# Shares of the second sequence formed by token groups, expert gates applied ahead of the scatter, and the experts' rows read back in whole token groups

### What is the reference?

```python
# layer 0, slots: every token gives shares (alpha) to its 8 best slots of 64
topk_vals, topk_idx = jax.lax.top_k(route_logits, 8)
topk_w = jax.nn.softmax(topk_vals, axis=-1)
alpha = (one_hot(topk_idx, 64) * topk_w[..., None]).sum(axis=-2)
slot_input = jnp.einsum('bts,btd->bsd', alpha, x)
denom = alpha.sum(axis=1) + 1e-08
si = slot_input / denom[..., None]
...
out = jnp.einsum('bts,bsd->btd', alpha, slot_values)

# layer 1, experts: every token goes to its 2 best experts of 8
probs = jax.nn.softmax(_ln(xf, rls, rlb) @ router_w.T + router_b, axis=-1)
topw, topi = jax.lax.top_k(probs, 2)
topw = topw / jnp.sum(topw, axis=-1, keepdims=True)
gates = zeros((T, 8)).at[arange(T)[:, None], topi].set(topw)
def expert(ls, lb, W1, B1, W2, B2):
    h = jax.nn.gelu(_ln(xf, ls, lb) @ W1.T + B1, approximate=False)
    return h @ W2.T + B2
out = jnp.einsum('te,etd->td', gates, vmap(expert)(els, elb, w1, b1, w2, b2))

# layer 1 as a whole
x = x + _L1_attn_ref(xn, ...) + _L1_ffn_ref(xn, ...)
```

### What was edited?

Layer 0: the second sequence's subtraction of the maximum moves into the pipelined loop, its finish follows that of the first sequence directly, with the last product split into four groups; TensorE starts the first sequence's sums when its shares are there, and takes the second's by groups. Layer 1: `gates()` runs straight after `positions()`, and writes both gates into two more columns of every sorted row (132 instead of 130 values), so the scatter into `x_sorted` waits for it. In the expert loop VectorE adds the bias into a new tile `YT`, picks the gate of the row's choice, and writes the gated row into `YB`. Rows of `y_by_choice` are numbered so that a partition's four tokens of a group are neighbours, and a load brings both choices of a whole group in pieces of 2 KB. `whole` tells after how many blocks a group is complete; a group's load waits for that many. VectorE then adds two `128x512` halves to each group, and ScalarE issues the stores.

```diff
@@ -32,7 +32,7 @@
 BW = BT * P
 NBLK = TOP * NTOK // BW + E
 XTILES = BT * (NBLK + 1)
-XW = C + 2
+XW = C + 4
 PAD_ID = TOP * NTOK
 NEG = -1.0e30
 
@@ -315,10 +315,16 @@
         o += BT * XW
         YB = [BIG[:, o + P * i:o + P * i + P] for i in range(BT)]
 
-        YR = [[BIG[:, 1024 * i + 512 * j:1024 * i + 512 * j + 512].rearrange("p (t c) -> p t c", t=TG)
-               for j in range(TOP)] for i in range(NG)]
-        IDT = sb("IDT", [P, BT, 2])
-        IDN = sb("IDN", [P, BT, 2])
+
+        YG = [a[:, 1024 * i:1024 * i + 1024].rearrange("p (j n) -> p j n", j=TOP)
+              for a in (BIG[:, NTOK:2 * NTOK], SM[:, 0:NTOK]) for i in range(NG // 2)]
+
+        THC, TH, THI = sb("THC", [P, NG, NTOK // BW]), sb("TH", [P, NG]), sb("THI", [P, NG], I32)
+
+        IDT = sb("IDT", [P, BT, XW - C])
+        IDN = sb("IDN", [P, BT, XW - C])
+        GAT = sb("GAT", [P, BT, 3])
+        YT = [sb(f"YT{t}", [P, P])[:, :] for t in range(BT)]
         DST = sb("DST", [P, BT, 2])
         DSTI = sb("DSTI", [P, BT], I32)
         IDS = sb("IDS", [P, XTILES])
@@ -338,6 +344,7 @@
         xi_ready, xi_used, x_turned, xT_ready = sem("xi_ready"), sem("xi_used"), sem("x_turned"), sem("xT_ready")
         idx_ready, y_copied, y_sent, y_in = sem("idx_ready"), sem("y_copied"), [sem(f"y_sent{t}") for t in range(BT)], [sem(f"y_in{g}") for g in range(NG)]
         out_ready = sem("out_ready")
+        rows_gated, y_biased, whole_ready = sem("rows_gated"), sem("y_biased"), sem("whole_ready")
         y_seen, loads_seen = sem("y_seen"), sem("loads_seen")
         BLR = sb("BLR", [P, E])
         gap_ready, gap_exp = sem("gap_ready"), sem("gap_exp")
@@ -433,6 +440,8 @@
             meet(sp, 4)
             sp.dma_start(MW2, moe_w2).then_inc(ld_w2, 16)
 
+            sp.wait_ge(whole_ready, 1)
+            whole = [sp.value_load(THI[0:1, g:g + 1], min_val=E - 1, max_val=NBLK) for g in range(NG)]
             sp.wait_ge(ff_ready, NG - 1)
             sp.wait_ge(ends_ready, 1)
             blocks = sp.value_load(BII[0:1, E - 1:E], min_val=E, max_val=NBLK)
@@ -444,18 +453,18 @@
             with sp.Fori(0, blocks) as k:
                 sp.wait_ge(xi_used, k + 1)
                 sp.dma_start(XI, block_rows(k + 1)).then_inc(xi_ready, 16)
+
+            y_groups = y_dram[0:TOP * NTOK, :].rearrange("(j g p t) c -> g p j (t c)", j=TOP, g=NG, t=TG)
+            for g in range(NG):
+                for t in range(BT):
+                    sp.wait_ge(y_sent[t], whole[g] * 16 + 16)
+                    sp.sem_inc(loads_seen, 1)
+                sp.dma_start(YG[g], y_groups[g]).then_inc(y_in[g], 16)
             sp.wait_ge(xi_ready, blocks * 16 + 16)
             sp.sem_inc(loads_seen, 1)
             for t in range(BT):
                 sp.wait_ge(y_sent[t], blocks * 16 + 16)
                 sp.sem_inc(loads_seen, 1)
-            for g in range(NG):
-                for j in range(TOP):
-                    src = y_dram[j * NTOK + g * GW:j * NTOK + (g + 1) * GW, :].rearrange("(t p) c -> p t c", p=P)
-                    sp.dma_start(YR[g][j], src).then_inc(y_in[g], 16)
-            for g in range(NG):
-                sp.wait_ge(out_ready, g + 1)
-                sp.dma_start(out_v[:, g * TG:(g + 1) * TG, :], ACC[:, g * TG:(g + 1) * TG, :]).then_inc(st_out, 16)
             sp.wait_ge(st_out, 16 * NG)
 
         @block.gpsimd
@@ -552,6 +561,7 @@
 
             pool.wait_ge(ft_out, 16 * NFILL)
             pool.wait_ge(pos_ready, 1)
+            pool.wait_ge(rows_gated, 1)
             pool.wait_ge(xl_ready, 4)
             def sort_row(n):
                 pool.indirect_dma_start(xs_dram, bass.IndirectOffsetOnAxis(ap=PJI[:, n // TOP, n % TOP:n % TOP + 1], axis=0),
@@ -669,10 +679,15 @@
                         last = mm(bank4[7][:, t, :], rw[i % 2][:, t * P:(t + 1) * P], m0["Wo"], start=True, stop=True)
                     last.then_inc(y_ready, 1)
 
-            meet(pe, 1)
+            pe.wait_ge(xt_ready, NG)
+            pe.wait_ge(xnTs_ready, NG)
             for b in range(B):
-                pe.wait_ge(alpha_ready, b + 1)
                 for t in range(NT // B):
+                    if b == 0 and t == 0:
+                        pe.wait_ge(alpha_ready, 1)
+                    if b == 1 and t % TG == 0:
+
+                        pe.wait_ge(alpha_ready, 2 + t // TG)
                     n = b * (NT // B) + t
                     last = mm(bank[b][64 * b:64 * b + 64, 0:C + 1], LG[:, n, :], XN[:, n, :],
                               start=(t == 0), stop=(t == NT // B - 1))
@@ -1004,7 +1019,7 @@
                     pe.wait_ge(xi_ready, k * 16 + 32)
                     turn_block()
                     for t in range(BT):
-                        pe.wait_ge(y_copied, k * BT + 1)
+                        pe.wait_ge(y_biased, k * BT + 1)
                         for f in range(NF):
                             if t == 0:
                                 pe.wait_ge(act_ready, k * NF + (f + 2))
@@ -1303,6 +1318,9 @@
                     for f in range(NF):
                         act.wait_ge(up_ready, k * NF + (f + 1))
                         A(HE[:, f, :], bank[f][:, 0:BW], ACT.Gelu, bias=co["b1"][:, e * NF + f:e * NF + f + 1]).then_inc(act_ready, 1)
+            for g in range(NG):
+                act.wait_ge(out_ready, g + 1)
+                act.dma_start(out_v[:, g * TG:(g + 1) * TG, :], ACC[:, g * TG:(g + 1) * TG, :]).then_inc(st_out, 16)
 
         @block.vector
         def _(dve):
@@ -1441,14 +1459,17 @@
                 st.wait()
                 st(V.reciprocal(rden_t[:, sl], rden_t[:, sl]))
                 st.wait()
-                V.tensor_tensor(LG[:, sl, :], LG[:, sl, :], rden_t[:, sl].unsqueeze(2).broadcast_to([P, NT // B, SLOTS]),
-                                ALU.mult).then_inc(alpha_ready, 1)
+                for sl in [sl] if b == 0 else [slice(g * TG, (g + 1) * TG) for g in range(GB, NG)]:
+                    n = sl.stop - sl.start
+                    V.tensor_tensor(LG[:, sl, :], LG[:, sl, :], rden_t[:, sl].unsqueeze(2).broadcast_to([P, n, SLOTS]),
+                                    ALU.mult).then_inc(alpha_ready, 1)
 
             for g in range(NG + 3):
                 if g == GB + 2:
                     alpha_start(0)
                 if g == NG + 2:
                     alpha_finish(0)
+                    alpha_finish(1)
                 if 1 <= g <= NG:
 
                     i = g - 1
@@ -1493,6 +1514,8 @@
                     st.wait()
                     for t in range(i * TG, (i + 1) * TG):
                         st(V.match_replace(LR[:, t, :], V8[:, t, :], LG[:, t, :], NEG))
+                if g == NG + 1:
+                    alpha_start(1)
                 if g >= 3:
                     i = g - 3
                     dve.wait_ge(y_ready, i + 1)
@@ -1504,11 +1527,8 @@
             dve.wait_ge(y_used, NG)
             V.memset(cst[:, 9:10], 0.0).then_inc(phase_done, 1)
 
-            alpha_start(1)
-            alpha_finish(1)
-
             dve.wait_ge(slot_pe, 1)
-            dve.wait_ge(alpha_ready, B)
+            dve.wait_ge(alpha_ready, 1 + GB)
             V.memset(cst[:, 11:12], 0.0).then_inc(slot_dve, 1)
             for b in range(B):
                 s = slice(64 * b, 64 * b + 64)
@@ -1667,7 +1687,9 @@
                 st.wait()
                 st(V.reciprocal(G12[:, 0, :], G12[:, 0, :]))
                 st.wait()
-                st(V.tensor_tensor(G12[:, 1, :], G12[:, 1, :], G12[:, 0, :], ALU.mult))
+                st(V.tensor_copy(XL[:, :, C + 2:C + 3], G12[:, 0, :].unsqueeze(2)))
+                V.tensor_tensor(XL[:, :, C + 3:C + 4], G12[:, 1, :].unsqueeze(2), G12[:, 0, :].unsqueeze(2), ALU.mult).then_inc(rows_gated, 1)
+                st.wait()
 
             def scan(g):
                 r = g % 2
@@ -1719,9 +1741,9 @@
             scan(3)
             add_scan(2)
             positions()
+            gates()
             add_scan(3)
             x2_statistics(1)
-            gates()
             scan(4)
             rests(0)
             add_scan(4)
@@ -1820,6 +1842,17 @@
             dve.wait_ge(x3_done, NT)
             V.memset(cst[:, 9:10], 0.0).then_inc(phase_done, 1)
 
+
+            nw = NTOK // BW
+            st(V.tensor_tensor(THC[:, :, :], CUM[:, E - 1, TG - 1:NT:TG].unsqueeze(2).broadcast_to([P, NG, nw]),
+                               ro["iota_blk"].unsqueeze(1).broadcast_to([P, NG, nw]), ALU.is_gt))
+            st.wait()
+            st(V.tensor_reduce(TH[:, :], THC[:, :, :], AX_X, ALU.add))
+            st.wait()
+            st(V.tensor_scalar(TH[:, :], TH[:, :], BI[:, E - 2:E - 1], None, ALU.add))
+            st.wait()
+            V.tensor_copy(THI[:, :], TH[:, :]).then_inc(whole_ready, 1)
+
             def ff_add(i):
                 sl = slice(i * TG, (i + 1) * TG)
                 dve.wait_ge(ff_ready, i + 1)
@@ -1850,38 +1883,43 @@
 
             dve.wait_ge(ld_b2, 16)
             dve.sem_inc(y_copied, 1)
+            dve.sem_inc(y_biased, 1)
```

(40 more changed lines are left out.)

### What does the profiler show before the change?

One profiled execution on the slowest core, in us unless ns is written; L12 is line 12 of the kernel. 1 busy time (PEld: TensorE's weight loads), 2 busy tenths in 40 slices (PEclk: granted clock), 3 DMA queues, 4 the chain that ended last, 5 costly groups with the idle time before them and its releaser, 6 DMA issues.

```text
span 773.6 us, 16710 instructions
## 1 busy us (share of the span) xinstructions
PE 622.7 (80%) x5346; PEld 448.6 (58%) x5346; DVE 530.7 (69%) x1495; ACT 464.3 (60%) x1184; POOL 420.2 (54%) x398
## 2 busy tenths in 40 slices
PE   0597856878666589998988999979999999999950
PEld 0254454755333356665656666635665899898940
DVE  6989874665977679998999999745555343333328
ACT  2534303267577789998999999944432456565620
POOL 4876100291166799999999778841000255444530
PEclk9879977558798859999999999999999999999985
DMA  8043200000058874644656830020000122222239
GB/s 291 25 113 93 56 28 1 0 1 1 4 127 187 218 182 69 104 65 66 100 83 111 111 46 2 3 110 0 1 1 0 44 74 68 69 71 66 68 98 269
DMA packets 77796, 58.53 MB, mean 76 GB/s; under 512 B 6688, under 2 KB 73760, under 8 KB 77472
## 3 DMA queue, kind: packets, MB, share of 16 engines
q1 hardware_dynamic: 73312, 48.69, 28.7%
q0 software_dynamic: 4416, 8.99, 4.2%
HBM read 34.82 MB, written 22.83 MB: 75 GB/s over the span
## 4 chain that ended last, share of the span: by engine, by line
PE 35%; POOL 19%; DVE 16%; issue 14%; DMA 9%; ACT 5%; SPq 1%; POOLq 0%; DVEq 0%; ACTq 0%
DMA y_by_choice<-BIG,DSTI 7%; POOL SM L589 6%; POOL x_sorted L557 6%; POOL R L589 4%; PE PS L982 4%; PE PS L1011 3%; PE PS L1003 3%; PE PS L943 3%; PE PS L891 3%; PE PS L944 3%; PE PS L661 2%; DVE ACC L1878 2%; PE PS L909 2%; PE PS L881 2%; PE PS L617 2%
## 5 line engine op out<-in xcount | busy, mean ns | idle before, releaser
L1232 ACT ACTIVATE SM<-PS,NM 128x128 f32<-128x128 f32 x512 | 150.2, 402 | 16.2 <-DVE NM L1779 15.6
L608 POOL DMA_INDIRECT y_by_choice<-BIG,DSTI x72 | 69.0, 958 | 153.6 <-DVE BIG L1872 142.7
L589 POOL TENSOR_TENSOR SM<-SM,M 128x512 f32<-128x512 f32 x77 | 97.3, 1274 | 9.2 <-ACT SM L1243 8.5
L1305 ACT ACTIVATE BIG<-PS,CO 128x256 f32<-128x256 f32 x144 | 63.7, 473 | 55.9 <-PE PS L1003 55.9
L477 POOL TENSOR_TENSOR RS<-VE,MH 128x8 f32<-128x8 f32 (+1 forms) x25 | 41.2, 1652 | 99.1 <-DVE VE L1343 72.4
L1775 DVE COPY_PREDICATED PS<-M,PS 128x512 f32<-128x512 uint32 x120 | 82.9, 691 | 14.5 <-PE PS L881 11.3
L1779 DVE TENSOR_REDUCE NM<-PS 128x4 f32<-128x512 f32 x128 | 88.1, 688 | 3.4
L1243 ACT COPY SM<-PS 128x512 f32<-128x512 f32 x128 | 80.9, 634 | 3.8 <-PE PS L891 3.8
L557 POOL DMA_INDIRECT x_sorted<-BIG,PJI x64 | 66.3, 1036 | 29.8 <-issue 29.6
L891 PE MATMUL PS<-M,SM 128*128 128x128 f32 x512 | 72.3, 286 | 0.0
L1011 PE MATMUL PS<-BIG 128*128 128x128 f32 x576 | 70.7, 276 | 1.4 <-DVE BIG L1872 1.4
(11 more groups left out here) (299 smaller groups left out, 1315.9 us busy)
## 6 DMA issues: line engine op xcount, KB each, us to landing
x_sorted<-SM SPq DMA_DIRECT2D x7, 715.0 KB, 5.8
BIG<-x_sorted SPq DMA_DIRECT2D x37, 130.0 KB, 2.2
BIG<-y_by_choice SPq DMA_DIRECT2D x16, 256.0 KB, 5.2
BIG<-k_parts SPq DMA_DIRECT2D x28, 144.0 KB
q_parts<-SM SPq DMA_DIRECT2D x8, 384.0 KB, 2.6
k_parts<-R SPq DMA_DIRECT2D x8, 384.0 KB, 3.4
BIG<-q_parts SPq DMA_DIRECT2D x32, 96.0 KB
BIG<-k_parts SPq DMA_DIRECT2D x32, 96.0 KB
```

Source lines behind the costliest of these rows:

```text
L589: nc.gpsimd.tensor_tensor(PC4[i % RT], PT4[i % RT], m2["maskcur"].unsqueeze(1).broadcast_to([P, HQ, P]), ALU.mult).then_inc(pc_ready, 1)
L608: pool.indirect_dma_start(y_dram, bass.IndirectOffsetOnAxis(ap=DSTI[:, t:t + 1], axis=0), YB[t], None).then_inc(y_sent[t], 16)
L1232: last = A(P4[i % R3][:, h, :], PSQ[i % 2][:, h, P:2 * P], ACT.Exp, bias=NM[:, i % 2, h:h + 1])
```

### What were the times without the change?

| of the profiled execution | value |
|---|---|
| its time | 775.41 us |
| span | 773.6 us |
| mean granted TensorE clock | 0.904 |
| TensorE matmul busy | 622.7 us, 80% |
| VectorE busy | 530.7 us, 69% |
| ScalarE busy | 464.3 us, 60% |
| GpSimd busy | 420.2 us, 54% |
| DMA: mean rate; packets under 2 KB | 76 GB/s; 73,760 of 77,796 |
| chain that ended last, largest engine shares | PE 35%, POOL 19%, DVE 16%, issue 14%, DMA 9% |
| chain, largest single piece | scatter of expert rows into `y_by_choice`, 7% |
| VectorE `128x512` product with a PSUM operand (feed-forward) | 687 ns mean |

### Did it help?

Run time went down by 0.86%.

The changed kernel takes 769.25 us, the median of four runs (768.49 to 771.19), beside 776.21 us for the kernel before (the median of four runs too): a ratio of 0.9914, 95% interval 0.9895 to 0.9933. It is faster, by about 7 us where 13 were forecast, and the time lies above the forecast range. The profiled execution took 769.33 us, with a span of 767.4 us and a mean granted clock of 0.906.

What follows compares the result with a forecast made beforehand. The prediction took VectorE's adds to bound the serial end and GpSimd the chain at the sort. From 776 us it took 14 off for the end and added 1 for the gates: 763 us, range 760 to 767.

Steps and rivals of the forecast that it cites:

- the tail: Kernel's end after the last scatter: sixteen ungated adds, loads starting around 740 us, last store near 760, 14 us earlier.
- VectorE sets this stretch: Serial end of the kernel before: VectorE's adds, 17.93 us in 64 pieces, were said to set its length.
- The second sequence's shares: Near 107 us: earlier shares leave TensorE, whose two sums already run back to back, as the limit; no gain.
- The gates ahead of the sort: Before GpSimd's first sorted row at 210.49: the gates delay it by about 1 us, 1 us lost.
- The loop: Expert loop: a scatter's round trip stays in the block period; 1 us allowed either way.
- The gating: Expert loop: about 1 us of small VectorE work added per block, while VectorE waits 44.8 us for scatters.
- The feared case: Strongest other side: longer VectorE row chain delays each scatter and the period 0.4 us; 36 blocks lose 14 us, time 777.

### Why the time fell by 7 us and not by 13

**What made the kernel faster.** The tail behind the last scatter fell from 24.44 to 20.51 us, because the choice rows are loaded in 2 KB pieces and eight transfers: with 512 B pieces and sixteen transfers put back alone, the tail measured 24.08 us and the time was 771.69 us. The expert loop, from the first copy of row numbers to the first load, took 1.5 us less (142.61 to 141.13), and the cause of that is open. In the changed kernel VectorE adds the bias into a tile that no scatter has to release, and TensorE's 1.4 us of idle behind VectorE's write is gone from its profile. But that idle was one single wait, behind one slow scatter, and the kernel before with its experts renumbered, so that another one runs last, does not show it either, though it lacks the new tile (busy, mean ns, then idle before and its releaser):

```profile
L1011 PE MATMUL PS<-BIG 128*128 128x128 f32 x576 | 71.5, 278 | 0.4 <-ACT BIG L1305 0.4
...
L1870 DVE CAST DSTI<-DST 128x1 int32<-128x1 f32 x72 | 11.1, 154 | 32.1 <-DMA y_by_choice<-BIG,DSTI 32.1
```

Its stretch is the longest of all, 143.4 us, with 1.9 us of TensorE's idle behind the load of a block, up to 610.03, and after it a granted clock of 0.50 (1.2 GHz) from 612 to 614 us. Three profiles with the new tile and the experts in their old order, that of the changed kernel and those of two variants of its tail, have 141.0 to 141.2 us. With the small pieces put back the kernel still ran at 0.9961 of the time of the kernel before (0.9945 to 0.9976), 3 us less, although its tail is only 0.4 us shorter; so something ahead of the tail is faster, and no run tells which step.

**The step that failed: the tail.** The prediction had eight groups of adds follow VectorE's loop at once. It started the loads near 740 us, beside the last scatters, let VectorE's adds set the pace from there, and took 14 us off the end. It was 3.9. The loads were issued at 746.89, behind the last scatter, all eight of them. A group's load waits until the blocks that hold its rows are scattered. With these inputs the last expert has 144 rows, one block, and each of the eight groups has 11 to 21 rows in it, so every group is complete only with the very last block. With the experts renumbered so that the one with 13 blocks runs last, and nothing else changed, the first load went out at 734.81, the adds ran from 743.88 to 754.58 without a gap, and the kernel took 760.5 us, a ratio of 0.9825 where the change as it stands has 0.9914. The same renumbering in the kernel before measured 0.9988. The order of the experts is therefore the main cause of the missing gain, shown by the run: 7.4 us from the loop's start to the end. For that order the step would nearly have held: from the loop's start at 606.55 to a forecast end near 760 there are 153.5 us, and that run took 154.3, though part of this agreement is luck, because slower scatters beside the loads held the loop's end up by 3.1 us, which was not forecast, and a loop shorter than forecast made up for part of it. The prediction read the code of the wait as if the last expert were long, and the profile's page does not show how many rows an expert has.

**A second error in the same term.** "VectorE sets this stretch" was said of the kernel before, and as a sequence it held, 17.66 us of adds and hardly a gap, but not for what stood behind it: the DMA share there is already 0.96. With VectorE's work cut to 10.90 us, near the 10.4 us forecast, and all loads issued late, the transfers of 6.3 MB became the limit. Leaving out half of the adds, 5.4 us of VectorE's time, shortened the tail by only 0.3 us, from 20.51 to 20.21. And with the short adds but 512 B pieces the tail kept 24.08 of the old 24.44 us. Shortening the engine that looked busiest, with the stores begun earlier, was worth about 0.4 us as long as the pieces stayed small. This error counts only where the loads go out late: with the largest expert last, and early loads, the adds did set the pace.

The profile fits a page of the Trainium skill, "DMA: Bandwidth & Descriptors", only in part. Its section "Where 436 GB/s comes from" holds that traffic between HBM and SBUF is bound by about 358 GB/s per core. By that, 6.3 MB alone would cost 17.6 us, an estimate from the page; the tail took 20.5 us. But from 756 to 763 us the changed kernel moved 376 GB/s, so here the measurement is above that limit (the last three figures are granted clock, DMA share and GB/s):

```profile
756.00:763.00 7.00, 0.00 (x0) 0.00 (x0) 5.95 (x9) 0.00 (x0) 0.00 (x0) 0.50 1.09 376
```

The same section of that page of the Trainium skill gives 425 GB/s as measured for a transfer of 16 MB.

**What held.** The second sequence's shares were said to bring nothing, since TensorE's sums follow each other already. From the end of the last replaced maximum to the end of the sums it took 15.45 us before (102.35 to 117.80) and 15.42 us after (99.98 to 115.40). The gates ahead of the sort were priced at 1 us: from the end of the positions to the first sorted row there were 0.95 us before and 1.86 after, 0.9 us more. The loop was given 1 us either way and gave 1.5. The gating was priced at 1 us of VectorE's time in a block; from 606 to 744 us VectorE is busy 80.14 us where it was 52.53, about 0.8 us for each of the 36 blocks. The feared case, in which this longer row chain stretches the block period by 0.4 us, did not come: the loop became shorter. VectorE's idle time behind scatters went from 44.8 to 35.3 us, but the kernel before with renumbered experts has 32.1 us, so that fall is not shown to be the change's.

### What carries over to other kernels?

A load that may start "as soon as its data are complete" gains only what lies between that moment and the old start; ask which producer finishes it, and count on the real inputs how much work stands behind. When a busy engine at the end of a kernel is relieved, look at the DMA share of the same stretch first, 0.96 here, and leave out part of the engine's work to see what it is worth: half of the adds left out gave 0.3 us, the larger pieces in fewer transfers 3.6. Loads that are moved beside a scatter can pay in the scatter's round trip, here 5.23 instead of 2.46 us. A wait that shows once in one profile is no price for a change; see first whether another profile of the same loop has it.

### What did the runs show of the hardware?

- The same bytes in 2 KB instead of 512 B pieces, and eight instead of sixteen transfers, moved at 307 instead of 261 GB/s over the tail. "DMA: Bandwidth & Descriptors" of the Trainium skill, section "Specifications", names 512 B as the least transfer for line rate; here a rate gap remained above it, and the runs do not part the size of the pieces from the number of transfers.
- A scatter of 128 rows of 512 B, 2.46 us from issue to landing ahead of the group loads, took 5.23 us when six group loads of 512 KB had been issued in the 3.6 us before it.
- In one profile of the kernel before the granted clock is 1.00 (2.4 GHz) up to 92.0 us, 0.50 (1.2 GHz) from 92.0 to 95.0, and 1.00 again from 95.5. TensorE had been idle for 0.96 us before the six `128x512` matmuls that began at 91.73, and they took 4.51 us; the clock rose again while TensorE was busy without a pause. In the profile of the kernel before with renumbered experts, the same program up to there, TensorE was idle for 0.96 us as well, the clock stayed at 1.00, and the six took 2.81 us. A lead of up to 1.7 us at this point says nothing about a change.
